# Selection threshold by digits counted on TensorE, with a second layout of the transposed tokens

## The edit

Stage 1: the tokens are loaded with up to eight transfers under way (four single tiles, then pairs), and the large weights follow them on the same queue. Tiles are normalised straight into base. ScalarE copies each transposed pair from PSUM twice: into xnT, and into xnP, where the four tokens of a block lie in four separate rows. The gate weights are the stationary operand with 512 tokens moving; the four result rows are given their bias and transposed back.

Stages 2 and 3: each score is mapped to two 16-bit parts with the order of floats. Eight rounds each fix four bits of the threshold: VectorE compares with fifteen edges and sums per partition, TensorE sums over partitions, VectorE takes the digit off. The count matmuls stand in the middle and at the end of each compression unit. Places come from two small prefix matmuls and a scan of 64 elements. The value bias is added by GpSimd (compressed) and VectorE (selected). The gather and the projections of selected tokens stand between the attention tiles 3 to 7, and all ten tiles are one chain.

```diff
+                for n, (t, w) in enumerate(loads):
+                    if n >= R:
+                        sp.wait_ge(x_in[n % R], 16 * (n // R))
+                    sp.dma_start(x1[:, t:t + w, :], x_rows[:, t:t + w, :]).then_inc(x_in[n % R], 16)
...
+                def turned(n):
...
                     act.wait_ge(transposed, n + 1)
...
+                    nc.scalar.copy(xnT[:, :, at:at + 2 * P], pT[:, n % 4].rearrange("p c k n -> p c (k n)")).then_inc(xnT_out, 1)
+                    nc.scalar.copy(xnP[:, :, b, :, blk:blk + 2 * P // RATIO].rearrange("p c r n -> p c n r"),
+                                   pT[:, n % 4].rearrange("p c k (n r) -> p c (k n) r", r=RATIO)).then_inc(xnP_out, 1)
...
+                def rows(i):
+                    act.wait_ge(gates_mm, i + 1)
...
+                    nc.scalar.activation(rows4[:, i % 2], pG[:, i % 2], ACT.Identity, bias=gate_b[:, 0:1]).then_inc(rows_out, 1)
...
-                def gate(n):
-                    i, g = n // 2, n % 2
-                    pe.wait_ge(xT_done, n + 1)
...
+                def gate(i):
+                    pe.wait_ge(xnT_out, 2 * i + 2)
+                    if i >= 2:
...
+                    for c in range(C):
+                        last = nc.tensor.matmul(pG[:, i % 2, :], v.wgs[:, c, :], xnT[:, c, 512 * i:512 * i + 512],
+                                                start=(c == 0), stop=(c == C - 1))
+                    last.then_inc(gates_mm, 1)
+
+                def back(i):
+                    pe.wait_ge(rows_out, i + 1)
+                    if i >= 2:
...
-                    for k in range(2):
-                        at = 4 * (2 * g + k)
-                        nc.tensor.matmul(pG[:, i % 2, at:at + 4], xTf[:, g, k, 0, :], v.wgs[:, 0, :], start=True, stop=False)
-                        last = nc.tensor.matmul(pG[:, i % 2, at:at + 4], xTf[:, g, k, 1, :], v.wgs[:, 1, :], start=False, stop=True)
-                    last.then_inc(gates_mm, 1)
+                    for k in range(G):
+                        last = nc.tensor.transpose(pB[:, i % 2, 4 * k:4 * k + 4], rows4[:, i % 2, k * P:(k + 1) * P],
+                                                   ident[0:4, 0:4])
+                    last.then_inc(back_mm, 1)
...
+                def bias(b):
+                    pool.wait_ge(proj_out, 4 + 8 * b + 8)
+                    nc.gpsimd.tensor_tensor(Vc[:, b], Vc[:, b], v.bv_b[:, :].unsqueeze(1).to_broadcast([P, CT, H]),
+                                            ALU.add).then_inc(biased, 1)
...
+                def count(n):
+                    pe.wait_ge(numbers, n + 1)
...
+                    nc.tensor.matmul(pN, ones_b[:, :], number[:, :, :].rearrange("p b d -> p (b d)"), start=True,
+                                     stop=True).then_inc(counted, 1)
+
+                def prefix():
+                    pe.wait_ge(kinds_out, 2)
+                    pe.wait_ge(upto_in, 3)
+                    both = kinds[:, :, :].rearrange("p k t -> p (k t)")
+                    nc.tensor.matmul(pK[:, 0].rearrange("p k t -> p (k t)"), upto[:, :], both, start=True, stop=True)
+                    nc.tensor.matmul(pK[:, 1].rearrange("p k t -> p (k t)"), ones[:, :], both, start=True,
+                                     stop=True).then_inc(kinds_mm, 1)
...
-                            last = nc.tensor.matmul(pJ[:, n % 2], v.wc_s[:, k, m * P:(m + 1) * P],
-                                                    xnT[:, c, bass.ds(b * L + r, NBLK, RATIO)],
+                            last = nc.tensor.matmul(pJ[:, n % 2], v.wc_s[:, k, m * P:(m + 1) * P], v.xnP[:, c, b, r, :],
                                                     start=(k == 0), stop=(k == RATIO * C - 1))
+                            if k == RATIO * C // 2 - 1:
+                                count(2 * n)
...
-                            nc.tensor.matmul(pJ[:, n % 2, 0:H], compT[:, b, c, i * P:(i + 1) * P], v.wv_s[:, c, :],
-                                             start=(c == 0), stop=False)
-                        last = nc.tensor.matmul(pJ[:, n % 2, 0:H], ones[0:1, :], v.bv_r[:, :], start=False, stop=True)
+                            last = nc.tensor.matmul(pJ[:, n % 2, 0:H], compT[:, b, c, i * P:(i + 1) * P], v.wv_s[:, c, :],
+                                                    start=(c == 0), stop=(c == C - 1))
...
-                nc.tensor.transpose(pS32, GS[:, :, 3], ident[:, :]).then_inc(s32_T, 1)
-                for n in range(AHEAD):
-                    unit(n)
...
-                for n in range(HC):
-                    if n + 1 < HC:
...
-                tile_output(HC - 1)
-                pe.wait_ge(place_ready, 1)
-                for t in range(TB):
-                    last = nc.tensor.transpose(pPC[:, t, :], srow[:, t * P:(t + 1) * P], ident[0:B, 0:B])
-                last.then_inc(place_T, 1)
-                pe.wait_ge(proj_out, len(units))
-                for b in range(B):
+                def gather(b):
+                    pe.wait_ge(proj_out, len(units))
                     for t in range(TB):
                         if b:
...
+                for n in range(AHEAD):
+                    unit(n)
+                    if n < B * C:
+                        count(2 * n + 1)
+                    elif n == B * C:
+                        prefix()
+                tile_scores(0)
+                for n in range(N):
                     if n + 1 < N:
                         tile_scores(n + 1)
                     tile_transposes(n)
-                    if n > HC:
+                    for k in fillers(n):
+                        unit(k)
+                    if n in (GATHER, GATHER + 1):
+                        gather(n - GATHER)
+                    elif n == GATHER + 2:
+                        turn_selected(0)
+                        turn_selected(1)
+                    elif n in (GATHER + 3, GATHER + 4):
+                        project_selected(n - GATHER - 3)
+                    if n >= 1:
                         tile_output(n - 1)
                     tile_context(n)
...
-                dve.wait_ge(s32_T, 1)
-                nc.vector.tensor_copy(S32[:, :], pS32).then_inc(s32_out, 1)
...
+                ch.link(nc.vector.tensor_scalar(score[:, :], GS[:, :, 3], 0.0, None, ALU.add))
+                ch.link(nc.vector.tensor_copy(parts[:, :, :], score[:, :].bitcast(U16).rearrange("p (t a) -> p a t", a=2)))
...
+                for n in range(ROUNDS):
+                    now, after = left[:, n % 2, :], left[:, (n + 1) % 2, :]
+                    ch.link(nc.vector.tensor_tensor(over[:, :, :, :], by_batch(now).unsqueeze(2).to_broadcast([P, B, DIG, TB]),
...
+                    if n:
+                        dve.wait_ge(counted, n)
...
+                        nc.vector.tensor_reduce(number[:, :, :], over[:, :, :, :], AX.X, ALU.add).then_inc(numbers, 1)
+                    dve.wait_ge(counted, n + 1)
+                    nc.vector.tensor_scalar(flag[:, :, :], pN.rearrange("p (b d) -> p b d", b=B), float(SEL), 65536.0,
+                                            ALU.is_ge, ALU.mult).then_inc(digits, 1)
...
+                    ch.link(nc.vector.reduce_sum(digit[:, :], flag[:, :, :], AX.X))
+                    ch.link(nc.vector.scalar_tensor_tensor(out=by_batch(after), in0=by_batch(now), scalar=16.0,
...
+                nc.vector.tensor_scalar(kinds[:, 0, :], left[:, 0, :], 0.0, None, ALU.is_gt).then_inc(kinds_out, 1)
+                nc.vector.tensor_scalar(kinds[:, 1, :], left[:, 0, :], 0.0, None, ALU.is_equal).then_inc(kinds_out, 1)
+                dve.wait_ge(kinds_mm, 1)
+                dve.wait_ge(again_in, 2)
+                flat = [x.rearrange("p k t -> p (k t)") for x in (again[:, :, :], runs[:, :, :], pK[:, 0], pK[:, 1])]
+                ch.link(nc.vector.tensor_tensor_scan(flat[1], flat[0], flat[3], 0.0, ALU.mult, ALU.add))
...
+                nc.vector.tensor_tensor(PC[:, :, :].rearrange("p t b -> p b t"), by_batch(cum[:, 0, :]), by_batch(fits[:, :]),
+                                        ALU.mult).then_inc(place_out, 1)
+                dve.wait_ge(place_out, 1)
+                dve.wait_ge(iota_done, 1)
+                for t in range(TB):
+                    nc.vector.tensor_scalar(OH[:, 0, t, :], iota_f[:, :], PC[:, t, 0:1], None,
+                                            ALU.is_equal).then_inc(onehot0, 1)
```

More of the change, by code:

```diff
@@ L125, in build @@
             GS = sb1("GS", [P, T, 4])
-            stage1(nc, layer1, sb, ps, sem, locals())
-            stage23(nc, layer1, sb, ps, sem, locals())
+            with ExitStack() as choice:
+                xnP = sb("xnP", [P, C, B, RATIO, NBLK], F32, choice)
+                stage1(nc, layer1, sb, ps, sem, locals())
+                stage23(nc, layer1, sb, ps, sem, locals())
             stage4(nc, layer1, sb, ps, sem, locals())
@@ L135, in stage1 @@
     v = Names(env)
-    x_rows, x1, base, xnT, ident, ones, GS = v.x_rows, v.x1, v.base, v.xnT, v.ident, v.ones, v.GS
```

(149 more changed lines are left out.)

191 lines of the change are left out of this document (64 added, 127 removed).

## The program it belongs to

```python
# x: (2, 2048, 256); layer 1 works on xn = layernorm(x)
gates = sigmoid(xn @ Wg + bg); gates = gates / (gates.sum(-1) + 1e-6)
compressed = xn.reshape(B, 512, 4 * 256) @ Wc + bc      # four neighbouring tokens make one
comp_out = attend(compressed)                           # q, k, v, softmax, single head
scores = (xn @ Ws + bs)[..., 0]
idx = sort(top_k(scores, 128).indices)
sel_out = attend(xn[idx])                               # 128 selected tokens per batch
win_out = attend(windows of 64 tokens, step 32)
out = concat(comp_out * gates[0], sel_out * gates[1], win_out * gates[2]) @ Wo + bo
x = x + normalise(0.5 * out + 0.5 * xn)
x = x + ffn_layer(layernorm(x))                         # causal attention and experts
```

## Where the time went without the edit

| what | before |
| --- | --- |
| time, median of 3 runs | 1843.02 us (1841.25 to 1846.3) |
| profiled execution: time, span | 1846.72 us, 1844.3 us |
| TensorE busy in the span | 1704.6 us (92%) |
| VectorE, ScalarE, GpSimd busy | 1228.1, 940.3, 561.2 us |
| stage 1, from the trace | 0 to about 56 us |
| stages 2 and 3 | about 56 to 240 us |
| TensorE busy, 185 to 206 us | 2.08 us, granted clock 0.58 |
| TensorE busy, 206 to 247 us | 35.71 us, granted clock 0.84 |

### Profiler output for the unedited kernel

The page is one execution under the profiler, slowest core; times in us unless marked ns, Lnnn a source line. Parts: engine busy times, 40 slices in busy tenths (PEclk is TensorE's granted clock), DMA queues, the critical chain, the costliest instruction groups (busy, mean ns, idle before and its releaser), DMA issues. The chain is left out here.

```text
span 1844.3 us, 29824 instructions
## 1 busy us (share of the span) xinstructions
PE 1704.6 (92%) x9161; PEld 854.3 (46%) x9161; DVE 1228.1 (67%) x3173; ACT 940.3 (51%) x2059; POOL 561.2 (30%) x846
## 2 busy tenths in 40 slices
PE   6999589697999999999999999999898599999996
PEld 6436456362333333333333333332487255555554
DVE  5737547778988888888888888885187243333342
ACT  3123035252676776767677676766676233333332
POOL 4000533483353230302103030000067344444443
PEclk9999799796999999999999999999997699999999
DMA  5000000102303003030300303000058577777774
GB/s 152 1 0 1 1 1 1 24 12 47 59 2 58 2 2 58 2 58 2 51 9 1 58 2 58 2 2 2 27 182 262 166 134 129 129 130 130 131 128 71
DMA packets 252588, 105.41 MB, mean 57 GB/s; under 512 B 208585, under 2 KB 248338, under 8 KB 252434
## 3 DMA queue, kind: packets, MB, share of 16 engines
q1 hardware_dynamic: 229632, 77.77, 20.3%
q0 software_dynamic: 13296, 18.23, 5.8%
q10 hardware_dynamic: 9506, 7.52, 1.3%
HBM read 30.49 MB, written 23.67 MB: 29 GB/s over the span
## 5 line engine op out<-in xcount | busy, mean ns | idle before, releaser
L1513 ACT ACTIVATE prob<-pS 128x512 f32<-128x512 f32 (+3 forms) x1280 | 597.7, 534 | 257.6 <-PE pS L1388 135.0
L1591 DVE TENSOR_REDUCE mx<-pM 128x1 f32<-128x512 f32 x768 | 503.1, 686 | 70.5 <-PE pM L1368 66.8
L1368 PE MATMUL pM<-KT,QT 96*128 96x512 bf16 (+3 forms) x1280 | 444.8, 358 | 9.8 <-DMA QT<-Qt 7.1
L1384 PE MATMUL pS<-QT,KT 99*128 99x512 bf16 (+3 forms) x1280 | 417.3, 351 | 3.3 <-ACT prob L1513 2.7
L1403 PE MATMUL pO<-prob,VV 128*32 128x512 f32 (+3 forms) x2560 | 301.2, 542 | 14.6 <-ACT prob L1513 14.3
L1587 DVE CUSTOM_DVE_ANT_0 junk<-pM,mask_row 128x128 bf16<-128x128 f32 (+3 forms) x512 | 241.6, 484 | 51.6 <-PE pM L1368 48.2
L2271 PE MATMUL pH<-w13T,QKV 128*128 x568 | 257.1, 596 | 20.1 <-ACT QKV L2297 20.1
L1368 PEld LDWEIGHTS pM<-KT,QT 96*128 96x128 bf16 x1280 | 124.3, 98 | 270.5 <-DVE mx L1591 110.0
L2330 DVE TENSOR_TENSOR QKV<-QKV,pH 128x512 f32<-128x512 f32 x71 | 48.8, 688 | 237.9 <-issue 205.4
L1291 POOL CAST mpart<-mneg 128x16 bf16<-128x16 f32 x32 | 6.8, 211 | 655.9 <-DVE mneg L1599 655.9
L1384 PEld LDWEIGHTS pS<-QT,KT 99*128 99x128 bf16 x1280 | 123.6, 98 | 143.9 <-ACT prob L1513 79.0
(11 more groups left out here) (324 smaller groups left out, 2136.2 us busy)
## 6 DMA issues: line engine op xcount, KB each, us to landing
raw<-in_ffn_w_dram SPq DMA_DIRECT2D x48, 256.0 KB, 3.9
QKV<-queue SPq DMA_DIRECT2D x71, 136.0 KB, 2.6
x<-_attn_hidden_states_dram SPq DMA_DIRECT2D x32, 128.0 KB, 2.4
out_dram<-x ACTq DMA_DIRECT2D x8, 512.0 KB, 4.6
QKV<-QKV SPq DMA_TRANSPOSE x142, 3.2
QT<-mrow SPq DMA_DIRECT2D x128, 3.0 KB
out_dram<-QKV POOLq DMA_INDIRECT x71, 3.8
wc_s<-in_attn_Wc_dram ACTq DMA_DIRECT2D x1, 1024.0 KB
```

Source lines behind the costliest of these rows:

```text
L1368: last = nc.tensor.matmul(pM[:, bank, 0:w], QT[0:ROWS, par, h, qt * P:(qt + 1) * P], KT[0:ROWS, par, 512 * part:512 * part + w], start=Tru ...
L1384: last = nc.tensor.matmul(pS[:, p % NSC, lo:512], KT[0:ROWS + 3, par, kt * P:(kt + 1) * P], QT[0:ROWS + 3, par, h, 512 * c + lo:512 * c + ...
L1513: nc.scalar.activation(prob[:, n % 3, h, lo:512], pS[:, p % NSC, lo:512], ACT.Exp, scale=SCALE).then_inc(s.head_exp, 1)
L1591: nc.vector.reduce_max(mx[:, h, qt, part:part + 1], pM[:, plan.bank[item], 0:w], AX.X).then_inc(s.unit_max, 1)
```

## A guess before measuring

TensorE was taken to set the pace, apart from waits of 14.2 and 18.9 us. Stage 1 gains 9 us, stages 2 and 3 about 51, together 60: 1843 - 60 = 1783, say 1784 us, range 1772 to 1798.

## On the chip

New time over old: 0.9573, so faster.

The changed kernel takes 1764.44 us (1762.01 to 1767.53) against 1842.79 us (1841.25 to 1846.3), a ratio of 0.9573 with a 95% interval of 0.9552 to 0.9595: 78 us less, and 8 us below the stated range.

What follows compares the result with a forecast made beforehand.

Steps and rivals of the forecast that it cites:

- the pace of stage 1: Stage 1, gate matmuls become sixteen of 512 columns plus 32 tiny transposes: about 0.4 us less per four tiles.
- the waits inside the attention tiles: Stages 2 and 3, TensorE's waits within the attention tiles: given no term in the forecast sum.
- the value bias: Stages 2 and 3: the bias rows, 5.6 us on TensorE, leave for GpSimd, minus 5 us.
- earlier first transpose: Stage 1: normalisation ahead of the next moments, token loads apart from 2.5 MB of weights; TensorE begins some 6 us earlier.
- compression: Stages 2 and 3: with xnP the 64 matmul entries should cost 29 us instead of 57.8, minus 28.
- selection's wait and the transposes of places: Stages 2 and 3: the 18.9 us wait for VectorE's scan goes, with 2.5 us of placement transposes, if digits keep up.
- gather and projections of selected tokens: Stages 2 and 3: they ran partly at the lower clock and get 3 us back.
- counts and prefix matmuls: Stages 2 and 3: counts and prefixes add 2 us.
- wait for GpSimd at the end: Stage end before stage 4: three of GpSimd's additions come behind the last compressed tile, charged 4 us.

## Afterwards

### Why the prediction was too cautious

The forecast was 1784 us, 59 less than before; the kernel took 1764.4 us, 78 less. The direction and the three places of the gain were right. The step that failed most, with 5.8 of the 19 us that were missing, is the pace of stage 1, where the token transposes were left at their old price; the second is the waits inside the attention tiles, which the sum put at nothing; the third is the value bias, priced too low.

**The main cause of the gain** is that TensorE reaches stage 4 at 161.75 us instead of 240.68, 78.9 us earlier: 29.1 in the compression by the layout of the tokens, 34.8 from there on, of which the selection's wait of 18.9 us is the largest part, and 15.1 in stage 1. Transposes of the tokens and gates are the work of stage 1; a group below is four tiles of 128 tokens. The terms of the forecast against the two timelines of TensorE, in us gained:

| term | forecast | measured |
| --- | --- | --- |
| earlier first transpose | 6 | 6.3 |
| pace of stage 1 from there | 3 | 8.8 |
| compression | 28 | 29.1 |
| value bias off TensorE | 5 | 7.6 |
| selection's wait and the transposes of places | 21.5 | 21.5 |
| gather and projections of selected tokens | 3 | 3.4 |
| counts and prefix matmuls | -2 | -0.4 |
| waits inside the attention tiles | none | 3.9 |
| wait for GpSimd at the end | -4 | -3.2 |

The counts are inside the measured compression, so only the prefixes stand in their row. Some 2 us of the 78.9 are left over in small pieces that nothing here takes apart.

**The compression** was forecast to gain 28 us, since its entries read every fourth token and came 0.90 us apart where neighbours came at 0.45. Right: 57.8 us became 28.6, and with the step of four put back alone they took 58.5 us, stage 4 began 29.8 us later and the kernel took 1796.5 us. On the Trainium skill's page "SBUF — State Buffer" the part "Door 1: The DMA port swizzle" speaks of lines of 16 bytes, with a penalty for each access that crosses to a new one. The doubling here, at a step of 16 bytes, agrees with that. The same note of the Trainium skill lets a read go as far as four float32 elements for free; taken as a step of four that is not what happened here, and the measurement decides. No other step was tried.

**The selection's wait** of 18.9 us was forecast to vanish, with a round of digits of about 2 us hidden behind 3.7 us of compression. Right: the only wait for a number is 0.2 us. With the comparison done three times in each round, 10.5 us more work for VectorE, stage 4 began only 2.4 us later and the kernel took 1769.2 us. The gather fell from 16.7 to 14.1 us: before, it came right after the wait, and its entries lasted 646 ns up to 211.5 us, at a granted clock of 0.50, and 380 ns later. That is in line with the 3 us forecast for gather and projections.

**Waits inside the attention tiles** were not in the sum: gather and projections were taken as removed from a wait, not as work that fills others. Now that the gather and the projections stand between the tiles, TensorE waits less for ScalarE's copies probT and ctxT. Before the change:

```profile
PE pC L440 <- ACT probT L548: 3.7, 5, 0.8
...
PE pO L452 <- ACT ctxT L554: 1.3, 3, 0.5
```

These 5.0 us became 1.1. With gather and projections put back behind the compressed tiles, TensorE's last matmul of the stage came 6.5 us later. Stage 4 began only 3.9 us later (1770.4 us for the kernel), as GpSimd ends the stage in both.

**The value bias** was charged with the 5.6 us of its own sixteen entries, rounded to 5. The value projection of a tile came every 1.69 us before (122.36 to 124.05) and comes every 0.91 us now (four in 77.32 to 80.95): 0.78 us for each of eight tiles, and 0.7 for each of the two selected ones, which the forecast left out.

**GpSimd's tail** was charged at 4 us. The wait before stage 4 grew from 2.75 to 6.0 us, so 3.2.

**The start of stage 1** was forecast 6 us earlier. It came at 7.96 us instead of 14.2. The reason was right only in part: with the weights back on ScalarE's queue the first transpose was still at 7.74 us, but the compression started 6.9 us later. What brings the first transpose forward, VectorE's order or the eight token transfers under way, was not separated.

**The pace of stage 1** was forecast at "about 0.4 us less per four tiles". It was 1.6 (4.91 to 3.32 us). The 34 us of gate entries that the forecast named overlap: started one after the other, the sixteen of a group took 3.15 us, and the four wide ones that replace them take 1.81. That alone is 1.3 us; a forecast of 0.4 leaves 0.9 us for the transposes back, which took 0.33. The transposes of the tokens, left at their old price, fell from 1.77 to 1.18 us a group. The old prices were those of TensorE's lower level. Groups by line of the kernel before, 20 to 50 us, then at the start of stage 4, and of the kernel after, 19 to 30 us:

```profile
L263 PE MATMUL pT<-ident,xf 128*128 128x128 f32 x51 | 14.0, 429 | 0.0
```

```profile
L787 PE MATMUL pO<-ident,wv_s 128*128 128x128 f32 x4 | 1.1, 428 | 2.8 <-PEq L347 2.8
```

```profile
L269 PE MATMUL pT<-ident,base 128*128 128x128 f32 x27 | 4.5, 287 | 0.0
```

Stretches of the kernel before (us, busy, granted clock, DMA share, GB/s):

```profile
38.00:44.00 6.00, 6.00 (x31) 1.00 0.00 0
...
207.00:212.00 5.00, 5.00 (x12) 0.50 0.02 5
...
241.00:244.00 3.00, 3.00 (x9) 0.50 0.03 5
```

The same 128x128 transposes last 429 ns in stage 1 and 428 ns around 241 us, where the granted clock is 0.50, that is 1.2 GHz of 2.4; after the change they last 287 ns. The row of 38 to 44 us prints 1.00 only because no clock was on record yet: the trace's first record, of the upper level, stands at 62.1 us before and at 16.1 us after the change, and a stretch without one prints 1.00. The durations agree: in the kernel before, the weight load of the compression that starts at 61.7 us lasted 310 ns and the next one, at 62.6 us, 208 ns. Ahead of the rise the engine had been doing the narrow gates, 128 stationary columns for four moving, all through stage 1, and then the compression from 56.3 us; after the change it was in its first group with wide gates (13.43 us on).

With the old gates alone put back a group took 5.21 us, the first compression entries were slow too, the kernel took 1780.1 us, and stage 4 began 15.1 us later. With wide matmuls added beside those old gates the gates' weight loads fell from 331 to 197 ns, but the level went back and forth and the kernel was no faster. At the upper level the sixteen narrow entries took 1.80 us there (40.96 to 42.77 us), as long as the four wide ones. So, as far as that run shows, what the new form of the gates gained it gained through the level. The Trainium skill, on its page "TensorE: Matmul & The Clock Gate", part 1, says that the throttled level is the default and that activity releases it. The slow entries at the start of every kernel here agree; but in the kernel before entries of TensorE filled the whole stretch from 20 to 50 us and the level stayed low, so activity of that kind did not release it, and there the measurement decides.

The two effects in stage 1 overlap: undoing the gates delays the compression by 13.5 us and undoing the queue by 6.9, while the stage as a whole gained 15.1. They are not to be added. With its second copy ScalarE now works through the same groups without a gap, 3.32 us each (27.05 to 30.37 us), so it has no room left there.

### What to carry to other kernels

Price a stage by the durations that the engine will have after the change, and compare one form of instruction across stretches: the same transpose lasted 429 ns in one stretch and 287 in another, and that told the level where the printed clock did not. Changing one form of matmul can then change the price of its neighbours, as the gates did here. A moving float32 operand with a step of four elements cost a matmul of 512 columns twice its time, and a second copy on ScalarE (1.06 us for 512 columns) was cheap against that, as long as ScalarE kept pace. Work taken out of a wait gains again where it fills the waits of another chain; count both, and look at which engine then ends the stage.

### What was not expected of the hardware

- The printed granted clock was 1.00 ahead of the trace's first clock record (62.1 us in the kernel before), in stretches whose instructions had the durations of 0.50 elsewhere: 429 ns for transposes and, with the old gates put back, 1061 ns for a 512-column entry that later took 593.
- In the kernel before, a compression entry with the step of four lasted 1078 ns from 56 to 62 us, at the lower level, and 1078 ns after it as well, at the upper one; only its weight loads changed (310 to 208 ns).
- With narrow and wide gates mixed the level changed back and forth: 0.50 from 28 to 31 us, 1.00 from 34 us on, and 0.68 again at 58 to 60 us, where the compression had begun.
- ScalarE's copy into xnP, which writes with a step of 2048 bytes, took 1056 ns, the plain copy of the same 128x512 elements 606 ns. Which side of it costs was not tried.
